# Row broadcasts of the first layer ordered behind the key moves, in a two-layer attention and expert kernel

**Profile.** The page is one execution under the profiler, slowest core; times in us unless marked ns, Lnnn a source line. Parts: engine busy times, 40 slices in busy tenths (PEclk is TensorE's granted clock), DMA queues, the critical chain, the costliest instruction groups (busy, mean ns, idle before and its releaser), DMA issues.

```text
span 169.5 us, 4088 instructions; the slowest of 8 cores (164.6 to 169.5 us)
## 1 busy us (share of the span) xinstructions
PE 158.1 (93%) x1243; PEld 125.9 (74%) x1243; DVE 119.5 (70%) x369; ACT 104.1 (61%) x240; POOL 47.8 (28%) x93
## 2 busy tenths in 40 slices
PE   7969999379999999999999999999999999999992
PEld 3557788256995897876887889887798699779751
DVE  6589799336997999675738898998279199662133
ACT  5936997220464578597269549760696679169930
POOL 5640014618399132220133005900000000000140
PEclk9999999956999999999999999999999999999999
DMA  7771115638995000001340326000000000000001
GB/s 141 226 254 24 27 34 122 142 35 197 123 282 188 0 4 0 0 4 22 75 125 2 72 74 155 26 0 0 4 0 6 0 0 4 0 0 4 0 4 62
DMA packets 7388, 10.33 MB, mean 61 GB/s; under 512 B 900, under 2 KB 6404, under 8 KB 7112
## 3 DMA queue, kind: packets, MB, share of 16 engines
q1 hardware_dynamic: 7216, 9.93, 24.6%
q10 hardware_dynamic: 152, 0.14, 0.3%
HBM read 8.36 MB, written 0.29 MB: 51 GB/s over the span
## 4 chain that ended last, share of the span: by engine, by line
PE 82%; DMA 8%; DVE 2%; ACT 2%; SPq 2%; issue 1%; POOL 0%; ACTq 0%; DVEq 0%
PE bank L810 16%; PE bank L826 14%; PE bank L844 13%; PE bank L909 8%; PE bank L900 8%; PE bank L886 4%; DMA in_rope_s<-in_rope 4%; DMA k_heads<-k_rows 4%; PE bank L793 3%; PE bank L853 2%; PE bank L765 2%; PE warm_ps L755 2%; PE bank L774 2%; PE bank L818 2%; PE bank L794 1%
## 5 line engine op out<-in xcount | busy, mean ns | idle before, releaser
L1001 ACT ACTIVATE probs<-bank 128x512 f32<-128x512 f32 (+1 forms) x112 | 55.8, 572 | 18.7 <-PE bank L826 15.7
L810 PE MATMUL bank<-k_heads,q_rows 128*128 128x512 f32 (+3 forms) x128 | 53.2, 449 | 4.0 <-DMA k_heads<-k_rows 4.0
L1202 DVE TENSOR_REDUCE row_max<-bank 128x1 f32<-128x512 f32 x64 | 42.1, 687 | 10.1 <-PE bank L810 9.6
L826 PE MATMUL bank<-q_maxed,k_heads 128*128 128x256 f32 x224 | 39.8, 290 | 0.2 <-DVE q_maxed L1207 0.2
L826 PEld LDWEIGHTS bank<-q_maxed,k_heads 128*128 128x128 f32 x224 | 35.6, 191 | 3.9 <-issue 0.4
L1199 DVE CUSTOM_DVE_ANT_0 bank<-bank,in_second_s 128x256 f32<-128x256 f32 (+1 forms) x64 | 30.2, 513 | 10.3 <-PE bank L810 9.8
L810 PEld LDWEIGHTS bank<-k_heads,q_rows 128*128 128x128 f32 x128 | 23.1, 193 | 8.5 <-issue 6.5
L844 PE MATMUL bank<-probs,v_ext 128*32 128x256 f32 (+1 forms) x448 | 25.6, 373 | 0.2
L1288 POOL CAST max_part<-row_max 128x8 fp32r<-128x8 f32 x16 | 3.2, 197 | 74.2 <-DVE row_max L1202 48.7
L1304 POOL TENSOR_TENSOR spread<-xnT,spread 128x256 f32<-128x256 f32 x28 | 20.0, 740 | 8.0 <-DMA spread<-expert_rows 8.0
L1028 ACT ACTIVATE hid<-bank 128x256 f32<-128x256 f32 x32 | 12.3, 389 | 16.2 <-PE bank L900 15.8
(11 more groups left out here) (125 smaller groups left out, 189.6 us busy)
## 6 DMA issues: line engine op xcount, KB each, us to landing
spread<-expert_rows SPq DMA_DIRECT2D x28, 128.0 KB, 5.3
in_w_s<-in_w SPq DMA_DIRECT2D x2, 1024.0 KB, 13.0
k_heads<-k_rows SPq DMA_DIRECT2D x8, 96.0 KB
in_second_s<-in_second SPq DMA_DIRECT2D x1, 645.5 KB, 9.5
in_rope_s<-in_rope SPq DMA_DIRECT2D x1, 512.0 KB, 7.3
in_expert_s<-in_expert SPq DMA_DIRECT2D x1, 512.0 KB, 10.2
k_heads<-k_rows SPq DMA_DIRECT2D x4, 72.0 KB
in_rows_s<-in_rows SPq DMA_DIRECT2D x1, 258.5 KB, 7.4
```

Of the source, the lines that this page charges most:

```text
L810: mm = pe.matmul(bank[:, c:c + n], q_rows[:, g, P * qb:P * qb + P], k_heads[:, g, m, 0:n], start=True, stop=True)
L826: mm = pe.matmul(bank[:, c:c + queries(t, q0)], k_heads[:, g, m, P * kb:P * kb + P], q_maxed[:, g, q0:HCOLS * (t + 1)], start=True, stop=True)
L1001: nc.scalar.activation(probs_of(l, g, t)[:, i, m, 0:n], W.bank(step)[:, 0:n], ACT.Exp, scale=1.0 / SQRT_DK)\
L1202: ins = dve.tensor_reduce(most, scores, AX.X, ALU.max)
```

**Old kernel.**

- median of 3 runs: 170.88 us (169.35 to 171.53)
- profiled execution, its own time: 171.22 us
- its span, slowest core (core 7): 169.5 us
- spans of all cores: 164.6 to 169.5 us
- TensorE matmul busy: 158.1 us (93%)
- VectorE, ScalarE, GpSimd busy: 119.5, 104.1, 47.8 us
- chain that ended last: PE 82%, DMA 8%
- longest single wait of TensorE behind the start: 4.0 us, for the DMA k_heads<-k_rows
- mean granted TensorE clock: 0.980 (core 7), 1.000 (core 3)

**Task.**

```python
xn = _layernorm(x)
s = _L0_attn_ref(xn, Wq, Wk, Wv, Wo)      # causal softmax(q k^T / sqrt(8)) v, then Wo
g = _silu(_L0_ffn_ref(xn, gate_w, expert_w))  # x + expert_w[argmax(x gate_w)] x
x = x + s * g
xn = _layernorm(x)
s = _L1_attn_ref(xn, Wq, bq, Wk, bk, Wv, bv, Wo, bo, slopes)
g = _silu(_L1_ffn_ref(xn, Wg, W1, W2))    # top 2 of 8 experts, relu between W1 and W2
x = x + s * g
```

**Modification.** In the first layer each broadcast `bc` gets one more need, the issue of the second half's key move (`("kz", 0, 1)`). Nominal durations of several steps are set to other values, and every constant of `RANK` is replaced. No instruction's form or operands are altered.

```diff
--- before.py
+++ after.py
@@ -142,15 +142,15 @@
 SLACK = {PE: 0.0, ACT_E: 0.0, DVE: 0.0, POOL: 0.083, SP: 0.0}
 STICK = 0.3
 RANK = {
-    "k": (-1114.73, -1140.15), "mT": (1139.58, -2406.54), "layer": -521.18, "chain": (-692.9, -672.49),
-    "lo": (-346.94, -3090.55), "sel": (1280.8, -83.52), "mx": (-3975.41, 3015.61), "st": (437.38, 3.53),
-    "pv": (-1423.04, 482.26), "oc": (340.35, -4206.89), "oT": (1097.89, -457.51), "v": (1518.98, -2245.5),
-    "gate": (1830.29, -1082.97), "gate2": (2978.74, 4949.98), "gate2_each": (-571.3, 241.94), "bc": (34.33, 1063.05),
-    "xe": (1224.31, 1195.31), "xe_each": (-514.5, -84.82), "y0": (1741.35, 3674.54), "h": (600.52, 124.31),
-    "y1": (-1371.81, 381.9), "hid": -1865.24, "slopes": 1514.68, "gating": (-1459.84, 3203.64),
-    "tail": (1059.73, 5750.45), "reader": (-1607.53, 183.98), "piece": -947.86, "kz": (259.01, 700.52),
-    "fixed": -780.31, "half": 1035.45, "path": 373.07, "near": 158.79, "near_each": -103.02, "later": 1203.63,
-    "zero": -913.95, "ones": (-1381.8, 293.03),
+    "k": (-1570.62, -1701.71), "mT": (845.49, -646.12), "layer": -1772.03, "chain": (-2716.39, -1545.11),
+    "lo": (-2008.6, -2451.58), "sel": (1582.59, -2276.47), "mx": (-6058.87, 4181.05), "st": (-1165.0, 120.65),
+    "pv": (-3756.29, 1243.16), "oc": (-681.29, -2930.62), "oT": (1199.74, -3959.47), "v": (-679.57, -1568.92),
+    "gate": (1362.81, -2280.18), "gate2": (3228.14, 2660.82), "gate2_each": (-677.93, 714.64),
+    "bc": (-1025.06, 949.42), "xe": (3393.78, 773.34), "xe_each": (-1162.56, -117.06), "y0": (2008.2, 5396.92),
+    "h": (700.96, 64.86), "y1": (-730.92, -151.26), "hid": -1992.41, "slopes": 1441.66, "gating": (-680.31, 2990.32),
+    "tail": (1562.76, 3789.23), "reader": (-3740.36, -2272.17), "piece": -1911.66, "kz": (375.87, 150.5),
+    "fixed": -2366.5, "half": 1221.79, "path": 1008.99, "near": -85.42, "near_each": 421.05, "later": 1605.72,
+    "zero": 1508.62, "ones": (-1914.33, -348.71),
 }
 
 
@@ -169,9 +169,9 @@
     for g in range(GROUPS):
         for engine, step in zero_steps(g):
             add(step, RANK["zero"] + 2 * g + (step[3] or 0), [ACT_FROM] if engine == ACT_E else [(("xn", 0, 1), DVE)],
-                (engine, 1.03 if engine == ACT_E else 1.85))
+                (engine, 1.04 if engine == ACT_E else 1.87))
     for n, groups in enumerate(FIXED_FOR):
-        add(("fixed", 0, n), RANK["fixed"] + n, [(step, engine) for g in groups for engine, step in zero_steps(g)], (SP, 0.75 * MEMBERS), (QUEUE, 2.3))
+        add(("fixed", 0, n), RANK["fixed"] + n, [(step, engine) for g in groups for engine, step in zero_steps(g)], (SP, 0.65 * MEMBERS), (QUEUE, 2.8))
     for l in LAYERS:
         add(("ones", l), RANK["ones"][l], [(("sel", 0, "k", 1, 0), ACT_E)] if l else [], (POOL, 1.85) if l == 0 else (ACT_E, 1.85))
         b, soon = RANK["layer"] * l, RANK["reader"][l]
@@ -218,8 +218,8 @@
                     add(("near", l, t, e), b + piece + RANK["near"] + RANK["near_each"] * e, [(("ohT", l, t), ACT_E), (("y0", 0, t, e), PE)],
                         (PE, 0.43), (DVE, 0.42))
                     continue
-                add(("bc", l, t, e), b + piece + RANK["bc"][l] + 0.01 * e, [(("ohT", l, t), ACT_E)] + ([(("y0", 0, t, e), PE)] if l else []),
-                    (SP, 2.9 if e == (NEAR if spread_near(l, t, 0) else 0) else 0.47), (QUEUE, (7.6, 5.3)[l]))
+                add(("bc", l, t, e), b + piece + RANK["bc"][l] + 0.01 * e, [(("ohT", l, t), ACT_E)] + ([(("y0", 0, t, e), PE)] if l else [(("kz", 0, 1), SP)]),
+                    (SP, 2.4 if e == (NEAR if spread_near(l, t, 0) else 0) else 0.47), (QUEUE, (5.0, 4.0)[l]))
                 add(("xe", l, t, e), b + piece + RANK["xe"][l] + RANK["xe_each"][l] * e,
                     [(("bc", l, t, e), QUEUE)] + ([XE_FROM + XE_EVERY * e] if l == 0 else []), (POOL, 0.19 + 1.08 * wide))
             if l == 0:
@@ -267,7 +267,7 @@
             read = [(("st", 0, g, 1, i, m), PE) for g in moved for i in range(len(T_PARTS[0][1])) for m in range(MEMBERS)] if l else \
                    [(step, engine) for g in moved for engine, step in zero_steps(g)]
             add(("kz", l, t), b + piece + RANK["kz"][l], [(("sel", l, "k", g, t), ACT_E) for g in moved] + read,
-                (SP, 0.7 * MEMBERS), (QUEUE, 2.3))
+                (SP, 0.82 * MEMBERS), (QUEUE, 1.7))
 
         before = {"s": None, "st": None, "pv": None}
 
@@ -319,10 +319,10 @@
             old = [(("oT", *((l, *sequence[n - OSB][::-1]) if n >= OSB else (l - 1, *sequence[n - OSB][::-1]))), PE)] if n >= OSB or l else []
             add(("oc", l, g, t), r, last + old, (ACT_E, 0.375))
             freed["O", l, g, t] = ("oc", l, g, t), ACT_E
-            add(("oT", l, g, t), r + RANK["oT"][l] - RANK["oc"][l], [(("oc", l, g, t), ACT_E)], (PE, 0.22), (DVE, 0.42))
+            add(("oT", l, g, t), r + RANK["oT"][l] - RANK["oc"][l], [(("oc", l, g, t), ACT_E)], (PE, 0.22), (DVE, 0.46))
         for t in HALVES:
             r = b + MEMBERS * GROUPS * (t + 1) + MEMBERS + RANK["tail"][l]
-            add(("onT", l, t), r, [(("oT", l, g, t), DVE) for g in range(GROUPS)], (PE, 0.22), (ACT_E, 0.42))
+            add(("onT", l, t), r, [(("oT", l, g, t), DVE) for g in range(GROUPS)], (PE, 0.22), (ACT_E, 0.5 if l else 0.4))
             add(("wo", l, t), r, [(("onT", l, t), ACT_E), (("gT", l, t), ACT_E), "second"], (PE, 0.43))
             add(("gated", l, t), r, [(("wo", l, t), PE), (("gT", l, t), ACT_E)], (DVE, 0.42))
             add(("res", l, t), r, [(("gated", l, t), DVE), *([(("bias", l, t), POOL)] if l else [])], (DVE, 0.42))
```

**Outcome.** Change in run time: +2.1%.

| | before | changed kernel |
|---|---|---|
| median | 170.64 us (4 runs) | 174.16 us (173.89 to 174.48, 4 runs) |
| ratio to before | | 1.0213 (95% interval 1.0143 to 1.0283) |
| profiled execution, its own time / its span | 171.22 / 169.5 us | 173.89 / 172.0 us (core 5) |
| TensorE's longest wait behind the start | 4.0 us, key move | 2.5 us, row maxima |
| its waits for GpSimd after 30 us | none | 5.2 us (4.3 + 0.9) |

Run again later, beside other kernels, the changed kernel took 173.17 us against 169.9 us: ratio 1.0227 (1.0152 to 1.0301). It is slower, clear of noise; whether by more than 2% isn't settled, as both intervals hold 1.02. The forecast was 165.9 us. Ratios compare fast executions alone, while a median also counts slow ones, in which some cores show a lower granted clock, so a ratio can differ a little from the quotient of two medians.

What follows compares the result with a forecast made beforehand. It took TensorE's 4.0 us stall for the second key move and about 2.5 us of half clock as on the chain: together 6.5 us, less about 1.5 us taken back, so 170.9 - 5.0 = 165.9 us, range 162.8 to 170.0.

Steps and rivals of the forecast that it cites:

- wait of 4.0 us for the key move: TensorE near 31 us, out of first-half work, stands still 4.03 us until the second key move lands; claimed to go.
- the 26.0 us of the forecast: SyncE's last piece of the second key move was to leave at about 26.0 us, instead of 28.43 us.
- an uncongested piece lands in 3 to 4 us: Estimated landing time of a key move without broadcasts in front, from 6.36 us with them; landing at 29 to 30 us.
- half-clock stretch (2.5 us): From 35 to 40 us the granted clock is 0.50, costing about 2.5 us; claimed to go with the stall.
- about 1.5 us: Taken back from the 6.5 us gain, for late expert products and re-ranked orders that would not fit every wait.
- some 3 us later: Delay claimed for the start of the first half's row broadcasts, once put behind both key moves.
- may come late once: Expert products that fill TensorE from 40 us on may be late once, through the delayed broadcasts; within the 1.5 us.
- gain of 5.0 us: Net gain forecast for the whole kernel: 170.9 - 5.0 = 165.9 us.
- dense second layer: TensorE busy 20.00 of 20 us from 80 us on; new orders can give little there and can lose something.
- strongest way to no gain: TensorE lacks expert products; an equal stall and second slow stretch move from 31 to about 40 us; time stays 170 us.

**Why the prediction was wrong.**

The main cause: the change did close the 4.0 us hole of TensorE, but the first layer's row broadcasts now came too late, and GpSimd, which works in order, held back row maxima that were ready behind multiplies that waited for those broadcasts. TensorE waited 5.2 us for GpSimd on the slowest core, where it had waited none before. This came about in two places. The broadcasts of the six multiplies that stand before the first of these maxima had all been issued by 29.3 us before, and now only by 34.9 us, while the maxima, with TensorE no longer held up at 31 us, were ready at 39.3 us instead of 44.9 us. And the broadcast issued last, at 39.3 us (40.1 us before), now had its multiply ahead of the second group's maxima, where the old order of GpSimd had it behind them. With the second row store issued beside the first and the 2 MB of weights issued later, and the order of every engine as in the change, the kernel took 166.4 us instead of 173.2 us, and the waits were gone.

Point by point:

- The forecast said that the wait of 4.0 us for the key move would go. It went: on every core of the changed kernel TensorE no longer waits for it (2.1 to 4.0 us before). The last piece left at 23.7 us, sooner than the 26.0 us of the forecast, since the new orders also write the last key rows sooner (by 19.4 us instead of 23.35 us). That an uncongested piece lands in 3 to 4 us was an estimate; as nothing waited for it, no trace shows the time.
- It said that the half-clock stretch (2.5 us) would go with it. That holds only where no new hole opened: core 0 ran at a granted clock of 1.000 and took 164.0 us. On the slowest core the loss to the clock was 3.4 us, as before (5 x 0.10 + 5 x 0.50 + 5 x 0.08 us between 30 and 45 us), only later, at 40 to 60 us. A hole moved is its slow stretch moved.
- It took back "about 1.5 us", because the broadcasts would start "some 3 us later" and the expert products "may come late once". This is the step that failed, by size and by path. Moved alone in the old kernel, the key move already turned the waits for it (2.1 to 4.0 us) into waits for GpSimd of up to 4.9 us, and cost 0.8% (ratio 1.0084, 1.0037 to 1.0131). The expert products, the path that it named, waited only 0.9 us on the slowest core of the changed kernel; the row maxima waited 4.3 us there, and with the key move alone the causal masks up to 3.4 us, because these share GpSimd's queue with the multiplies. Instead of a gain of 5.0 us came a loss of 3.5 us (170.64 to 174.16 us).
- What the 3 us left out is the store of the second half's rows. It stood behind three broadcasts, and thirteen more stood behind it. The first store, right behind the eight key moves, landed in 2.02 us; the second took 2.3 us on core 0 and 5.67 us on core 5. With this round trip hidden the changed kernel took 169.04 us. The profile before already showed it: SyncE's second store, behind six broadcasts, was issued at 29.87 us there, and ten broadcasts started at 35.20 us. The Trainium skill ("DMA: Bandwidth & Descriptors", section "Queues, rings and completion order") has a rule for it: a DMA's semaphore increment lands only after every earlier write of the same DMA engine. The 5.67 us behind three broadcasts agree with it; the 2.3 us of core 0, behind the same three, show how far the size varies.
- It left the weights out altogether. They are issued right behind the last broadcasts, at 39.85 us; the last of those on the chain then took 9.81 us to land. The kernel before had them in the same place (40.55 us), with broadcasts of up to 9.5 us and no wait of TensorE for them; new is that the multiply that needs the last broadcast stands ahead of row maxima. With the weights held back the kernel took 169.8 us, and the second hole of its slowest core was gone.
- It feared for the dense second layer. There was nothing to fear: from 60 to 150 us TensorE is busy for 89.2 to 89.5 of 90 us on all cores of the changed kernel, and for 89.5 to 89.7 in the kernel before, and the same orders reach a ratio of 0.983.
- Its strongest way to no gain was a stall of the same size moved to about 40 us, with the time at 170 us. That is nearly what happened; the waiting steps were named wrongly, a second hole at 52 us was missing, and the time went to 174 us.

What stays open: the move alone costs 0.8%, the whole change 2.1 to 2.3%. The rest comes with the new nominal times and ranks, which put 13 instead of 10 broadcasts behind the second store and place GpSimd's steps anew (the multiply of the last broadcast among them); the nominal times and the ranks weren't tried apart, since each alone gives another order on every engine. With the two late row maxima moved ahead of the multiplies by hand the changed kernel took 171.55 us (ratio 1.015, 1.0064 to 1.0236), so that part of it may be GpSimd's order, though the intervals overlap; how much is the nominal time of the broadcasts wasn't tried. Nor were the two edits, the early store and the late weights, tried on the kernel before: they show what held the changed kernel back, not what the change is worth beside them.

**What to carry to other kernels.**

When a transfer is given priority, list what is then behind it, and follow each late item to every engine that handles it in order: what stands behind it in that engine's queue pays, not only what uses it. Look for round trips (a store that must land before its readers are issued) inside the queue that is being reordered; issuing such a store early, ahead of all broadcasts, was worth 2.8% here, and keeping a 2 MB load out of the way, which was issued at 39.85 us and first used at 82.5 us, 2.4% (0.9978 / 1.0227); both together were worth 3.9% (0.9826 / 1.0227), less than the sum. Take the time of the slowest core, and compare the cores of one execution: one that happens to be undisturbed hints at what the kernel could do.

**What the runs showed of the hardware.**

- An 8 KB store to DRAM landed in 2.0 us right behind eight key moves, and in 2.3 to 5.7 us behind three broadcasts of 128 KB, differently from core to core in one execution.
- Odd and even cores differed in the changed kernel: in its second profiled execution the thirteen broadcasts started at 29.3 to 31.3 us on cores 0, 2, 4 and 6 and at 31.7 to 32.8 us on cores 1, 3, 5 and 7 (29.6 to 32.3 and 32.1 to 33.6 us in the first). Spans were 163.6 to 168.8 and 169.7 to 171.4 us. Other executions of the same kernel don't all divide so (in one an even core, 2, was the slowest, with 172.7 us). Why isn't known; with the early store and the late weights all cores are within 1.2 us.
- The first layer's slowest broadcast took 9.81 us to land on core 5 with the weights beside it; with them held back until GpSimd's last multiply the longest on any core took 7.5 us. It isn't the weights alone: with the early store, so sixteen broadcasts in one piece, and the weights held back, it took up to 8.6 us.
